# Matmuls without a reader in TensorE's waits at the start of an attention and mixture-of-experts kernel

**Profiler page.** One profiled execution on the slowest core, in us unless ns is written; L12 is line 12 of the kernel. 1 busy time (PEld: TensorE's weight loads), 2 busy tenths in 40 slices (PEclk: granted clock), 3 DMA queues, 4 the chain that ended last, 5 costly groups with the idle time before them and its releaser, 6 DMA issues.

```text
span 512.1 us, 14462 instructions
## 1 busy us (share of the span) xinstructions
PE 456.0 (89%) x4469; PEld 326.4 (64%) x4469; DVE 365.1 (71%) x1048; ACT 319.6 (62%) x775; POOL 248.9 (49%) x444
## 2 busy tenths in 40 slices
PE   3678998999999999999999899998999999999800
PEld 2233554555555555555655479898999999999700
DVE  4476785898898888989998545587565555656337
ACT  2135875888888888888888764443444444444534
POOL 5130332446654466545455654660466666666610
PEclk9999997999999999999999989999999999999955
DMA  7323424342223222322230035013122222221067
GB/s 239 89 86 106 138 76 141 99 113 83 68 84 88 78 80 64 97 74 84 83 96 30 23 146 214 17 38 89 35 74 76 83 72 73 73 79 61 32 226 266
DMA packets 53728, 48.30 MB, mean 94 GB/s; under 512 B 7464, under 2 KB 48211, under 8 KB 53676
## 3 DMA queue, kind: packets, MB, share of 16 engines
q1 hardware_dynamic: 49132, 39.22, 25.5%
q0 software_dynamic: 4544, 8.44, 4.7%
HBM read 25.24 MB, written 23.04 MB: 94 GB/s over the span
## 4 chain that ended last, share of the span: by engine, by line
PE 59%; POOL 11%; issue 10%; DMA 6%; DVE 6%; SPq 4%; ACT 3%; POOLq 1%; DVEq 0%; ACTq 0%
PE ps L1489 13%; PE ps L773 8%; PE ps L743 6%; PE ps L758 6%; PE ps L1480 3%; PE ps L1478 3%; PE ps L1479 3%; POOL xrows L455 3%; PE ps L784 2%; POOL xrow L430 2%; DMA ka<-dk 2%; PE ps L825 2%; POOL orows L1708 2%; DVE negmax L1199 2%; PE ps L817 2%
## 5 line engine op out<-in xcount | busy, mean ns | idle before, releaser
L1199 DVE TENSOR_REDUCE negmax<-ps 128x2 f32<-128x512 f32 x256 | 167.2, 685 | 25.4 <-PE ps L743 21.6
L540 ACT ACTIVATE probs<-ps 128x512 f32<-128x512 f32 x256 | 141.8, 590 | 19.1 <-PE ps L758 18.2
L455 POOL DMA_INDIRECT xrows<-xrow,slot x64 | 64.1, 1002 | 57.5 <-issue 50.4
L743 PE MATMUL ps<-ka,qa 32*128 32x256 bf16 x512 | 67.0, 284 | 10.4 <-ACT records L507 3.6
L773 PE MATMUL ps<-probs,vx 128*32 128x256 f32 x1024 | 70.6, 394 | 0.7 <-ACT probs L540 0.7
L758 PE MATMUL ps<-qa,ka 32*128 32x256 bf16 x512 | 68.4, 278 | 0.3
L1708 POOL DMA_INDIRECT orows<-vx,probs x40 | 42.2, 1054 | 39.9 <-DVE vx L1646 29.2
L1708 POOL DMA_INDIRECT orows<-vx,ka x38 | 39.9, 1049 | 21.6 <-DVE vx L1646 14.0
L743 PEld LDWEIGHTS ps<-ka,qa 32*128 32x128 bf16 x512 | 26.0, 94 | 30.3 <-DVE negmax L1199 10.2
L773 PEld LDWEIGHTS ps<-probs,vx 128*32 128x32 f32 x1024 | 27.2, 111 | 26.5 <-issue 13.9
L405 POOL TENSOR_TENSOR xn<-xs,y 128x256 f32<-128x256 f32 (+1 forms) x16 | 10.1, 629 | 62.4 <-PE ps L810 58.4
(11 more groups left out here) (208 smaller groups left out, 1098.8 us busy)
## 6 DMA issues: line engine op xcount, KB each, us to landing
xrows<-pad_row SPq DMA_DIRECT2D x8, 516.0 KB, 4.2
qa<-dq SPq DMA_DIRECT2D x32, 128.0 KB, 2.1
ka<-dk SPq DMA_DIRECT2D x32, 128.0 KB, 2.3
probs<-xrows SPq DMA_DIRECT2D x20, 129.0 KB, 2.1
ka<-xrows SPq DMA_DIRECT2D x19, 129.0 KB, 2.1
dq<-qk_parts SPq DMA_DIRECT2D x16, 128.0 KB, 2.3
dk<-qk_parts SPq DMA_DIRECT2D x16, 128.0 KB, 2.3
w1f<-L_ffn_W SPq DMA_DIRECT2D x8, 256.0 KB, 3.1
```

The costliest lines, as they stand in the source:

```text
L455: nc.gpsimd.indirect_dma_start(out=xrows, out_offset=bass.IndirectOffsetOnAxis(ap=slot[par][:, n:n + 1], axis=0), in_=xrow[par][:, q, k, : ...
L540: nc.scalar.activation(probs[g % 2][:, 2 * (u % 2) + a, :, :].rearrange("p q t -> p (q t)"), ps_st[a], ACT.Exp).then_inc(s["exp_r"], 1)
L743: last = nc.tensor.matmul(ps_s1[QT * u + q][:, t, :], qa[par][rows, g, t * P:(t + 1) * P], ka[par][rows, g, :], start=True, stop=True, til ...
L1199: nc.vector.tensor_reduce(negmax[par][:, :, 2 * u + q], ps_s1[QT * u + q], AX.X, ALU.max, negate=True).then_inc(s["max_r"], 1)
```

**Old kernel.**

| what | us |
|---|---|
| median of 3 executions (lowest to highest) | 514.89 (513.42 to 516.65) |
| the profiled execution: time, span | 513.99, 512.1 |
| busy over the span: TensorE, VectorE, ScalarE, GpSimd | 456.0, 365.1, 319.6, 248.9 |
| TensorE busy from 0 to 48 us | 30.61 |
| VectorE busy from 0 to 48 us | 27.85 |
| TensorE's pieces in the chain of waits, 5.91 to 20.63 us, summed | 8.6 |
| the same from 41.17 to 48.84 us | 7.6 |
| mean granted clock of TensorE over the span | 0.967 of full speed |

**Computes.**

```python
def attn(x):                       # 16 heads of 8 features
    q, k, v = heads(x @ Wq.T), heads(x @ Wk.T), heads(x @ Wv.T)
    q_c, k_c = q - q.mean(-1), k - k.mean(-1)
    cov = einsum('bhqd,bhkd->bhqk', q_c, k_c) / d
    var = einsum('bhqo,bhko->bhqk', q_var, k_var) / d      # variances over d
    return join(softmax(cov + var) @ v) @ Wo.T

def moe(x):                        # 8 experts, 2 of them for each token
    weights, idx = top2(softmax(x @ Wg))
    y = sum over the two experts: weight * (silu(x @ W1[e] + b1[e]) @ W2[e] + b2[e])
    return y + 0.1 * (silu(x @ Ws1 + bs1) @ Ws2 + bs2)

x = x + attn(layernorm(x))
x = x + moe(layernorm(x))
```

**Modification.** TensorE gets matmuls of a 128x128 by a 128x512 bf16 tile of ones, which write a PSUM bank that nobody reads at that time. Ten stand ahead of the first wait for loads, two after the weight products, four and six after the variances and projections of batch 0, fourteen after the biases (in iteration 0, ahead of its wait for ScalarE), and two after every second group of scores of batch 0. VectorE fills the two tiles of ones first of all.

```diff
--- before.py
+++ after.py
@@ -187,6 +187,7 @@
         b2r = sb("b2r", [1, (NE + 1) * E])
         ones_f = sb("ones_f", [1, P])
         eps = sb("eps", [P, 1])
+        warm = sb("warm", [P, 512], BF16)
         ident_b, tri_b, ones_b = sb("ident_b", [P, P], BF16), sb("tri_b", [P, P], BF16), sb("ones_b", [P, P], BF16)
         fill = sb("fill", [P, 2, G, S], BF16)
         st1 = sb("st1", [P, NT, 6])
@@ -240,7 +241,7 @@
             return max((m for m in range(n) if s1_banks[m] == s1_banks[n]),
                        default=max(m for m in range(len(s1_banks)) if s1_banks[m] == s1_banks[n]) - len(s1_banks)) + 1
 
-        names = """c_in w_in b_in w2_in fill_out set_ps set_r vx_init fill_r init_r ln1 ln1l y1_r ln1c0 ln1c1 ones_r
+        names = """c_in w_in b_in w2_in fill_out set_ps set_r vx_init fill_r init_r ln1 ln1l y1_r ln1c0 ln1c1 ones_r warm_r
             xn_r xnc xt_ps xnT_r qk_ps qk_hi_r sq_r qk_lo_r var_ps var_hi_r var_lo_r rows_out vars_out
             max_r m_r mt_ps mt_r s1_ps st_ps exp_r pv_ps ot_r ott_ps rd_r on_r ont_ps onT_r v_ps v_r
             wo_ps x2_r x2c ln_r y0c n2d y0_r n2c xrow_r x2keep x2t_ps x2nT_r xkeep rt_ps lg_r rtc v8_r keep_r taken_r pos_ps pos_r posc slot_r
@@ -699,11 +700,19 @@
             @block.tensor
             def _(pe):
 
+                def keep_warm(n):
+
+                    for _ in range(n):
+                        nc.tensor.matmul(ps_pv, ones_b[:, :], warm[:, :], start=True, stop=True)
+
+                pe.wait_ge(s["warm_r"], 1)
+                keep_warm(10)
                 pe.wait_ge(s["c_in"], 16)
                 pe.wait_ge(s["w_in"], 16 * 4)
                 for n, m in enumerate(("centre_q", "centre", "ident", "ident")):
                     last = nc.tensor.matmul(ps[:, 0, n * E:(n + 1) * E], wraw[:, n, :], con(m), start=True, stop=True)
                 last.then_inc(s["set_ps"], 1)
+                keep_warm(2)
 
                 def biases():
 
@@ -716,6 +725,7 @@
                         n = min(512, (NE + 1) * E - 512 * a)
                         last = nc.tensor.matmul(ps[:, 1 + a, 0:n], ones_f[:, :], b2r[:, 512 * a:512 * a + n], start=True, stop=True)
                     last.then_inc(s["set_ps"], 1)
+                    keep_warm(14)
                     pe.wait_ge(s["set_r"], 2)
 
                 pe.wait_ge(s["set_r"], 1)
@@ -743,6 +753,8 @@
                         last = nc.tensor.matmul(ps_s1[QT * u + q][:, t, :], qa[par][rows, g, t * P:(t + 1) * P], ka[par][rows, g, :],
                                                 start=True, stop=True, tile_position=(rows.start, 0))
                     last.then_inc(s["s1_ps"], 1)
+                    if isinstance(i, int) and i == 0 and q == 1:
+                        keep_warm(2)
 
                 def second(i, par, u, a):
 
@@ -801,6 +813,8 @@
                     nc.tensor.matmul(bank[0:ROWS, 0:S], con("ind_q"), qk_sq[:, 0, :], start=True, stop=True, tile_position=(0, 0))
                     nc.tensor.matmul(bank[ROWS:2 * ROWS, 0:S], con("ind_k"), qk_sq[:, 1, :], start=True, stop=True,
                                      tile_position=(0, ROWS)).then_inc(s["var_ps"], 1)
+                    if isinstance(b, int) and b == 0:
+                        keep_warm(4)
 
                 def tokens_in(b):
 
@@ -816,6 +830,8 @@
                     bank = misc("QK", "qk_lo_r", b + 1)
                     nc.tensor.matmul(bank[:, 0:S], wqT[:, :], xnT[bp][:, :], start=True, stop=True)
                     nc.tensor.matmul(bank[:, S:2 * S], wkT[:, :], xnT[bp][:, :], start=True, stop=True).then_inc(s["qk_ps"], 1)
+                    if isinstance(b, int) and b == 0:
+                        keep_warm(6)
 
                 def values_in(b, bp):
 
@@ -1064,13 +1080,14 @@
                     c.done()
                     nc.vector.scalar_tensor_tensor(nmr1[:, r], mv1[:, r, 0], -1.0, y1[:, r], ALU.mult, ALU.mult).then_inc(s["ln1"], 1)
 
+                nc.vector.memset(ones_b[:, :], 1.0)
+                nc.vector.memset(warm[:, :], 1.0).then_inc(s["warm_r"], 1)
                 nc.vector.memset(eps[:, :], EPS)
                 moments_1(0, ln1[0])
                 scales_1(0, ln1[0], *CHUNKS[0])
                 dve.wait_ge(s["c_in"], 16)
                 nc.vector.tensor_copy(ident_b[:, :], con("ident"))
                 nc.vector.tensor_copy(tri_b[:, :], con("tri"))
-                nc.vector.memset(ones_b[:, :], 1.0)
                 nc.vector.memset(taken_sum[:, :, :], 0.0).then_inc(s["tsum_r"], 1)
                 nc.vector.memset(ones_f[:, :], 1.0).then_inc(s["ones_r"], 1)
                 moments_1(1, ln1[1])
```

**Effect.** The edit cost 1.2% of the run time.

The kernel with the extra matmuls takes 521.59 us (median of 4, 521.00 to 523.07) against 515.77 us (median of 4 beside it). The ratio is 1.0115, with an interval of 1.0058 to 1.0172: slower by a little over 1%. Executions of one kernel differ by several microseconds, so a profile shows one case; medians and ranges here are over all executions, while a ratio leaves out those more than 1.5% above the fastest of the same kernel.

A forecast was written before the change was run, and what follows sets the result against it. The prediction read the early kernel as a chain of waits, much of it on TensorE at its lower speed. Gains of 3.6, 1.3 and 2.5 us sum to 7.4, less about 0.6, giving 508 us, range 503 to 514.

The forecast's parts named there:

- The extra matmuls bring the faster speed forward: TensorE up to about 48 us: the q and k projection pair shortens from 2.05 to 1.12 us, a factor of 0.55.
- a price of 0.6 us in all: Whole change: about 0.6 us taken off the 7.4 us gain for extra matmuls that run into real work.
- The setup saves 3.6 us: From 5.91 to 27.41 us: TensorE's part saves 3.9 us, loads allow nearly the same, so 3.6 us is counted.
- Batch 0's maxima leave 1.3 us to win: From 27.45 to 41.1 us: VectorE is held about 11.7 of 13.0 us, so at most 1.3 us is left.
- Batch 1 gains 2.5 us: From 41 to 48.8 us: TensorE holds nearly all the chain; VectorE, busy for half of it, allows 2.5 us.
- After that each batch paces itself, and an earlier start comes out as an earlier end: Behind 48.8 us: batches pace themselves, so the earlier start should stay as an earlier end; no further gain counted.
- The other side: Setup to batch 0's scores: no early speed, fillers overrun the wait and delay maxima; about 519 us; slower by over 1%: 0.06.

**Why the prediction was wrong.**

The forecast was 508 us; the kernel took 521.6, 5.8 us more than before. The main cause in its trace is that the faster clock, which the extra matmuls did bring up early, did not last: the granted clock stood at 0.50 from 28 to 41 us, and there the 16 extra matmuls between the first batch's scores were extra work in TensorE's stream. Five of their eight pairs took 1.03 us each, and 5.3 us of them lie in the chain of waits between 27.5 and 40.4 us. Put alone into the kernel before, whose products also run at the slower speed there, these 16 made it slower by 1.85% (522.60 us, ratio 1.0185, 1.0101 to 1.0268).

They are not the whole of it. Without them the changed kernel still took 519.08 us, 1.0077 times the kernel before (1.0022 to 1.0133), and its trace shows the clock at 0.50 from 32 to 54 us, into the second batch. Doubled to 32, they made the loss no larger (518.92 us, ratio 1.0069). So the effects don't add up. What these traces share is a stretch of scores at half clock, at different places; why the clock is low there is not shown.

- *The extra matmuls bring the faster speed forward.* Right for the setup: the projection pair at 10 us took 1.10 us from start to end, as forecast. Wrong for the time behind it, and this is the step that failed. The forecast took the faster speed, once reached, to last, and so put the extra matmuls at a price of 0.6 us in all. The clock fell at 17.7 us, in the middle of the bias products, came back at 25 us, and stood at 0.50 from 28 to 41 us, with TensorE busy in every microsecond of it.
- *The setup saves 3.6 us.* TensorE did finish batch 1's projections at 16.5 instead of 19.5 us, but only 0.4 us reached the scores. ScalarE's next copy needs a buffer that batch 0's stores must have read, and these stores, at 15.0 us before and after, wait for a 5.2 us store of pad rows. The forecast checked the loads at 21 us and not the stores ahead of them. With the wait for the pad rows' store moved behind them the scores started at 24.73 us instead of 27.07, and the median was 514.2 us (508.3 to 523.9).
- *Batch 0's maxima leave 1.3 us to win.* VectorE was busy for 11.0 of these 13.0 us in the kernel before, not the 11.7 of the forecast, so that 2.0 us lay open. But the sign was wrong: batch 0's last maxima were done 4.2 us later than before. VectorE was no longer the limit, TensorE's own stream was. Where the clock happened to stay up, in one execution with 21 matmuls ahead of the scores, a pair cost 0.61 us and batch 0 was done 1.3 us early.
- *Batch 1 gains 2.5 us.* It gained 3.2 us up to its middle, at full clock. But the load for its second half is issued behind stores that come late with batch 0: at 48.32 us instead of 44.97. The faster TensorE then waited 1.42 us for it, the clock fell behind that wait and stood at 0.50 from 52 to 58 us, and batch 1 ended 5.1 us late. With a wait of 1.82 us at 69.6 us, again with a fall of the clock behind it, batch 2 ended 7.5 us late.
- *After that each batch paces itself, and an earlier start comes out as an earlier end.* Right once four batches are done: the offset is 7.0 us there and 6.9 us after 14. The forecast let that begin behind batch 1, but by 91 us TensorE stood in three waits for loads, 6.1 us in all (at 50, 70 and 88 us; the kernel before had two, 3.2 us). An early start was lost there, too: with the pad rows' wait moved, batch 0 was done 3.7 us early and batch 3 0.5 us late.
- *The other side.* The forecast named this way, with 519 us: a speed that does not rise early, 14 matmuls behind the biases that overrun the wait, and matmuls between the scores that delay the maxima. Only the last came true. The speed did rise early, and the 14 ended at 25.24 us, 1.8 us before the scores could start. So the time came near 519 us by another road: a clock that rose and fell again. That road had no price in the forecast, though nothing in the trace of before bore out that the clock would stay up once it rose.

What stays open: why the clock fell at 17.7 and at 28 us; the wait just ahead of the scores does not settle it, since behind 1.83 us the clock fell and, in an execution with 21 matmuls ahead of the scores, behind 1.84 us it stayed up. And why the clock came up at 48 us in the kernel before and only at 55 to 57 us in the kernels with the early matmuls and none between the scores, on nearly the same stream of scores. In both their traces batch 1 loses 3.4 us while the clock is low; that this makes up the 0.4 to 0.8% by which their medians are slower is argued, not shown.

**What to carry to other kernels.**

A matmul without a reader costs what TensorE's clock makes of it at that place: here a pair took 1.03 us at half clock and 0.61 us at full, and at half clock, in a stage where TensorE had little slack, it was plain extra work. So keep such fillers out of stages that TensorE limits at the slower speed, and check in the trace that the clock is still up when the work they are meant for begins. A place in TensorE's waits is not enough either: the 22 in the setup alone brought no gain (518.94 us, ratio 1.0042, 0.9999 to 1.0084). And follow an early gain through the buffers: here a wait for a store ahead of the ones that mattered took most of it, and later the loads and the low clock took what was left.

**What the hardware showed.**

TensorE's busy share doesn't tell the clock: it was 1.00 from 28 to 41 us with the granted clock at 0.50 all along, in a stream of scores on 32 rows and other products on 128, and the clock fell at 17.7 us in products of a single row, with no single idle time over 0.73 us in the 5 us ahead. The Trainium skill, in "TensorE: Matmul & The Clock Gate", section "What's actually happening", ties the clock to how busy the array has recently been. In these stretches the profile's busy column alone would not have told the clock.

The Trainium skill's page "TensorE: Matmul & The Clock Gate", section "HAM oscillation — how this bites in real kernels", tells of a wait for data that lets the clock fall, so that the next work starts slow. The trace agrees in the order of events: a wait of 1.42 us at 50.3 us, then 0.50 from 52 to 58 us. Not every such wait did that: behind one of 1.02 us at 64.5 us in the kernel before, the clock stayed at 1.00.

The granted clock reads 1.00 in the kernel before up to 48 us, while its products take nearly twice what they take later (1.19 us at 10 us, 0.70 us at 53 us). In that trace the column's first change is a fall, at 82.7 us; ahead of it the durations of the same product tell the speed, and the column does not. So the mean granted clock of the kernel before, 0.967, is too high to be set beside that of a kernel whose clock was seen to fall early.
